# Wide products that nobody reads in the two node stages of a graph network kernel

### What does this kernel compute?

```python
# layer 0, head of the graph attention
h = (_layernorm(x).reshape(M, 256) @ W_gat)            # 256 -> 16
a_src, a_dst = (h * att_src).sum(-1), (h * att_dst).sum(-1)
...
# layer 1, router of eight experts
xn = (x - mu) * rsqrt(var + EPS) * gamma + beta
logits = xn @ Wr + br                                  # 256 -> 8
top_vals, top_idx = top_k(logits, 2)
```

### What was edited?

A helper issues products of the 128 x 128 zeros with a 512-column operand of zeros into a PSUM bank of their own. In both stages sixteen of them stand ahead of the first transposes (in the router behind the small transpose of gamma and beta), and three between the transposes of group g and the products of group g-1.

```diff
+def keep_warm(pe, c, ps, count):
+
+    for _ in range(count):
+        pe.matmul(ps[:], c.zeros_b[:], c.zeros_b[:].unsqueeze(1).broadcast_to([128, 4, 128]), start=True, stop=True)
...
 def block_gat_tables(nc, c, io):
...
+        ps_warm = m.ps("ps_warm", [128, 512])
...
+                keep_warm(pe, c, ps_warm, 16)
                 turn_group(pe, c, ps_turn, norm.xl_ready, turn_free, turned, 0)
                 pe.wait_ge(w_in, 48)
                 for g in range(1, len(NODE_GROUPS)):
                     turn_group(pe, c, ps_turn, norm.xl_ready, turn_free, turned, g)
+                    keep_warm(pe, c, ps_warm, 3)
                     product(g - 1)
                 product(len(NODE_GROUPS) - 1).then_inc(h_summed, 1)
...
 def block_router(nc, c, io):
...
+        ps_warm = m.ps("ps_warm", [128, 512])
...
                 pe.transpose(ps_affine[:, 0:2 * K], affine[:], c.ident[0:2 * K, 0:2 * K]).then_inc(affine_turned, 1)
+                keep_warm(pe, c, ps_warm, 16)
                 turn_group(pe, c, ps_turn, norm.xl_ready, turn_free, turned, 0)
                 pe.wait_ge(w_in, 32)
                 for g in range(1, len(NODE_GROUPS)):
                     turn_group(pe, c, ps_turn, norm.xl_ready, turn_free, turned, g)
+                    keep_warm(pe, c, ps_warm, 3)
                     product(g - 1)
                 product(len(NODE_GROUPS) - 1).then_inc(summed, 1)
```

### What did one profiled run look like?

One profiled execution on the slowest core, in us unless ns is written; L12 is line 12 of the kernel. 1 busy time (PEld: TensorE's weight loads), 2 busy tenths in 40 slices (PEclk: granted clock), 3 DMA queues, 4 the chain that ended last, 5 costly groups with the idle time before them and its releaser, 6 DMA issues. The chain is left out here.

```text
span 1816.7 us, 29009 instructions
## 1 busy us (share of the span) xinstructions
PE 1238.9 (68%) x8183; PEld 906.8 (50%) x8184; DVE 1270.8 (70%) x2900; ACT 336.4 (19%) x775; POOL 912.3 (50%) x914
## 2 busy tenths in 40 slices
PE   2567445888888489997163666766666646699990
PEld 0366343444444178996142333344444326699990
DVE  5966847999999667775825888866666675544444
ACT  1202200000000024443130111111111102244440
POOL 2000037777776046664027777777777720355540
PEclk9655557999999789999585898877777765799995
DMA  5043031121214024444649744344343327122227
GB/s 133 3 161 119 1 103 37 31 37 31 36 31 123 12 77 135 134 137 136 180 149 345 182 108 108 106 107 108 106 107 107 106 63 256 38 73 69 72 64 220
DMA packets 81807, 188.49 MB, mean 104 GB/s; under 512 B 20770, under 2 KB 38824, under 8 KB 81056
## 3 DMA queue, kind: packets, MB, share of 16 engines
q0 software_dynamic: 38960, 86.81, 18.5%
q1 hardware_dynamic: 42756, 100.68, 17.9%
HBM read 156.44 MB, written 31.39 MB: 103 GB/s over the span
## 5 line engine op out<-in xcount | busy, mean ns | idle before, releaser
L1664 POOL DMA_INDIRECT windows_ring<-z_table,tables_src_i x415 | 399.2, 962 | 175.6 <-issue 123.3
L1688 PE MATMUL windows_part<-windows_ring,windows_prob 128*125 128x257 f32 x830 | 318.4, 519 | 156.2 <-DVE windows_acc L1781 139.6
L1688 PEld LDWEIGHTS windows_part<-windows_ring,windows_prob 128*125 128x125 f32 x830 | 184.2, 249 | 290.1 <-issue 264.7
L893 POOL DMA_INDIRECT gat_edges_ring<-h_table,gat_edges_src_i x256 | 249.7, 975 | 88.1 <-issue 77.7
L935 PE MATMUL gat_edges_ps_sum<-gat_edges_payload,gat_edges_hi_hot 128*125 128x500 f32 x512 | 240.2, 625 | 60.3 <-DVE gat_edges_payload L1014 60.2
L1326 PEld LDWEIGHTS L_ffn_ps_h<-L_ffn_xs_t,L_ffn_w_now 128*128 128x128 f32 x1728 | 210.4, 194 | 17.1 <-DVE L_ffn_w_now L1391 6.1
L1326 PE MATMUL L_ffn_ps_h<-L_ffn_xs_t,L_ffn_w_now 128*128 128x128 f32 x1728 | 214.8, 278 | 5.5 <-DVE L_ffn_xs_t L1396 3.6
L1287 POOL DMA_INDIRECT L_ffn_xs<-x_rows,L_ffn_from_i x108 | 121.0, 1121 | 184.4 <-DVE L_ffn_to_i L1139 152.1
L1336 PE MATMUL L_ffn_ps_y<-L_ffn_w_all,L_ffn_hidden_s 128*128 x864 | 204.0, 379 | 0.0
L1298 POOL DMA_INDIRECT y_rows<-L_ffn_y,L_ffn_to_i x108 | 126.7, 1173 | 145.6 <-DVE L_ffn_y L1408 145.6
L935 PEld LDWEIGHTS gat_edges_ps_sum<-gat_edges_payload,gat_edges_hi_hot 128*125 128x125 f32 x512 | 100.2, 201 | 180.0 <-issue 115.1
(11 more groups left out here) (396 smaller groups left out, 1481.4 us busy)
## 6 DMA issues: line engine op xcount, KB each, us to landing
windows_dst_line<-dst_line_dram SPq DMA_DIRECT2D x24, 576.0 KB
gcn_hi_line<-hi_line_dram SPq DMA_DIRECT2D x26, 512.0 KB, 4.7
L_ffn_attr<-in_edge_attr_dram SPq DMA_DIRECT2D x50, 250.0 KB
L_ffn_w_all<-in_L_ffn_W_dram SPq DMA_DIRECT2D x24, 512.0 KB
gat_edges_hi_line<-hi_line_dram SPq DMA_DIRECT2D x32, 250.0 KB
windows_ring<-z_table,tables_src_i POOLq DMA_INDIRECT x415, 2.8
L_ffn_y_back<-y_rows SPq DMA_DIRECT2D x10, 560.0 KB
gat_edges_ring<-h_table,gat_edges_src_i POOLq DMA_INDIRECT x256, 2.4
```

The costliest lines, as they stand in the source:

```text
L893: pool.indirect_dma_start(ring[:, slot, u, :], None, c.h_table, at).then_inc(gathered[slot], 16)
L1664: pool.indirect_dma_start(ring[:, s, u, :], None, c.z_table, at).then_inc(gathered[s], 16)
L1688: ins = pe.matmul(part[bank][:, 0:D + 1], prob[:, half, u, :], ring[:, s, u, 0:D + 1], start=True, stop=True)
```

### How long did it take before?

| | |
|---|---|
| time, median of 3 runs | 1822.0 us (1820.07 to 1823.82) |
| the profiled execution's own time | 1818.5 us |
| its span | 1816.7 us |
| mean granted clock of TensorE | 0.795 |
| TensorE busy | 1238.9 us, 68% of the span |
| VectorE busy | 1270.8 us, 70% |
| transposes of the first node stage | 209.9 to 238.0 us |
| its products | 214.8 to 242.3 us |
| transposes of the router | 1497.6 to 1525.7 us |
| its products | 1502.5 to 1529.9 us |

### What happened to the run time?

New time over old: 0.9921, so faster.

| | before | with the change |
|---|---|---|
| time, median of 6 runs each | 1818.84 us (1812.88 to 1823.82) | 1804.27 us (1800.19 to 1810.04) |
| ratio, 95% interval | | 0.9921 [0.9901, 0.9942] |
| the profiled execution's own time | 1818.5 us | 1800.19 us |
| its span | 1816.7 us | 1798.4 us |
| mean granted clock | 0.795 | 0.812 |

What follows compares the result with a forecast made beforehand. The prediction took TensorE at half clock to bound both node stages; 8 us off the first and 7.5 off the router summed to -15.5 us, 1806 us, range 1799 to 1824.

Steps and rivals of the forecast that it cites:

- Main cause: Both node stages: TensorE sets the end, always busy at granted clock 0.50; one group of four columns takes 4.93 us.
- the rise to the leading sixteen: Start of both stages: sixteen dense wide products raise the clock within their at most 7.5 us.
- the three per group hold it: Each of six groups per stage: three wide products keep the clock up, a group taking 3.2 us on TensorE.
- The 10 us a stage: Each node stage: five periods save 1.5 us each and the last twenty products about 2 us, near 10 us.
- The price of a wide product: Both stages: 512 columns cost 0.47 us at the low clock and 0.23 us at the high level.
- The store behind the stage: First stage: the normalised rows' store starts only 2 to 3 us earlier, holding back the table store; 8 us counted.
- The router: 7.5 us forecast: Router: leading products delay the transposes by some 2.5 us, 7.5 us remain, and nothing behind catches on them.
- the last twenty products: End of each node stage: at the raised clock they save about 2 us.
- VectorE as the new limit: Both stages: with TensorE at 3.2 us a group, VectorE's 3.42 us a group becomes the limit.

### Why was the prediction right in sum and off in the first stage?

The forecast was 1806 us with 1799 to 1824, the measured median 1804.27 us (ratio 0.9921 [0.9901, 0.9942]). The closeness of the sum is in part luck. I had taken 15.5 us off 1822.0, the median of three runs; the median of six is 1818.84, from which the same 15.5 us lead to 1803.3. And of the 15.5 us the two stages gave only 12.4: the first 4.1 where I counted 8, the router 8.3 where I counted 7.5.

**Main cause: right, and shown.** The prediction said that TensorE sets the end of both node stages at half its clock, and that wide products would lift it to the high level. Behind their first transposes the two stages used to run at a granted clock of 0.50 although TensorE was 100% busy in them; with the change the clock is 1.00 in most of both, a group of transposes and products comes every 3.20 us instead of 4.93, and products are summed 6.1 us sooner in the first stage (38.5 to 32.4 us) and 8.3 us sooner in the router (38.4 to 30.1 us). With the same 34 products per stage in the same places but 8 columns wide, the clock stayed at 0.50 and the kernel was slower (1.0027 [1.0011, 1.0044]). The Trainium skill, TensorE: Matmul & The Clock Gate, section "What's actually happening", says that the default state is throttled and that activity releases the throttle. The trace of the leading wide products agrees: 0.50 in the first half of them in the first stage and 1.00 in the second half, and in the router 0.50 for fourteen of the sixteen. Being busy was not enough, though: with the leading sixteen alone TensorE was busy in every part of 26.5 us of the first stage, and the clock stayed at 0.50.

What kept the clock of these stages low in the kernel before is shown only in part. Neither fp32 nor a weight load for each product is enough to keep it low, as the experts of the kernel before have both, with wider products, and were at 1.00 from 1572 to 1580 us, with TensorE as busy. The lines of its page, with as many weight loads (PEld) as products (PE) of 128 columns:

```profile
L1326 PEld LDWEIGHTS L_ffn_ps_h<-L_ffn_xs_t,L_ffn_w_now 128*128 128x128 f32 x1728 | 210.4, 194 | 17.1 <-DVE L_ffn_w_now L1391 6.1
L1326 PE MATMUL L_ffn_ps_h<-L_ffn_xs_t,L_ffn_w_now 128*128 128x128 f32 x1728 | 214.8, 278 | 5.5 <-DVE L_ffn_xs_t L1396 3.6
```

What sets the two node stages apart is the products' 8 or 16 columns and the transposes, of 125 columns. No run takes the one without the other, so the share of each is open.

**Which part does the work.** The prediction gave the rise to the leading sixteen and the holding to the three per group. Holding by the three is shown, as the sixteen did not hold it. With the sixteen alone the clock fell again within two groups and the gain was not measurable (0.9991 [0.9977, 1.0005]). With the three alone it rose by itself at the second group that had them and stayed, for 0.9966 [0.9940, 0.9991]. By the times of the stages the three alone bring 3.2 + 5.1 = 8.3 of the 12.4 us; the sixteen ahead of them bring 0.9 us more at the end of the first stage, which can be chance, and 3.2 us in the router. The ratios put the share of the three lower (about 6 of 14 us), with intervals too wide to say how much; the profiled execution of the kernel with the three alone is also one of those with the highest granted clocks of its ten, and may show them too well.

**The step that failed: "the three per group hold it", in the first stage.** There the leading products ended before VectorE had the second group ready. TensorE was idle for 2.40 us between the transposes of the first two groups, and the clock fell to 0.50 from about 210.2 to 217.0 us, just as the first of the three-product sets began. With nine more wide products in that gap it stayed at 1.00 and the stage's products were done at 29.0 us instead of 32.4. The 10 us a stage that I had counted are there when the clock is held (38.5 - 29.0 = 9.5 us); the fall took 3.3 of them. What let the clock fall is narrowed down and not settled: it may be the pause itself or the 4.7 us from the last leading product to the first of the three. With the sixteen alone the clock of the router fell without any pause longer than 0.52 us, so missing wide products can do it by themselves; no run filled the gap with narrow ones. In the router of the changed kernel the leading products ran into the transposes, so no such gap arose.

**The price of a wide product: right.** I had bounded it at 0.47 us at the low level and 0.23 us at the high one; they came every 0.42 and about every 0.21 us.

**The store behind the stage: right in kind, too small with the clock held.** I took 2 us off the first stage since the store of the normalised rows holds back the table's store. It did go out only 2.65 us earlier, as I had counted. From 6.1 us at the products 4.1 us were left at the stage's end, so 2.0 us went there. With the gap filled it was 3.0 us: 9.5 at the products, 6.5 at the end. In the three traced kernels with a shortened first stage and the store in place, the next stage began 17.6 to 17.8 us behind the issue of that store. With the store moved to the next stage (and the gap filled) the stage ended 3.0 us earlier, and the time from the table's store to the next stage was back at 4.84 us, as before the change. So of the 3.9 us that the first stage fell short of its 8, the clock's fall is 2.3 (the end moved from 42.3 to 39.9 us with the gap filled), and 1.5 are the store, which would have taken 3.0 us instead of 2, and the 9.5 us in place of 10.

**The router: 7.5 us forecast, 8.3 measured, from terms that were off in both directions.** The leading products delayed the first transposes by 2.9 us (first group normalised at 1487.7, first transpose at 1490.68), close to the 2.5 counted. But the first products came only 1.0 us later, counted from the stage's start (11.7 instead of 10.7 us), since in the kernel before TensorE then waited for VectorE's second group and transposed it at half clock. The four full groups behind them saved 1.73 us each instead of 1.5, the next one 1.1. And the last twenty products, which no wide ones follow, took 2.89 instead of 4.21 us, so 1.3 us less and not 2: the clock fell to 0.50 again while they ran, as it did in the first stage (2.94 us). The gain reached the experts behind the router whole: from the router's first load to their first gather it was 66.8 us before and 58.5 after.

**VectorE as the new limit: wrong in the changed kernel.** I had expected groups every 3.42 us at VectorE's pace. TensorE was behind from the start of both stages (by its slow group in one, by the leading products in the other), so it caught up at its own 3.20 us and was 100% busy from 218 to 228 us. Only with the gap filled did groups of the first stage come at 3.41 us.

**The rest of the measured gain.** The two stages explain 12.4 us; the ratio says 14.4, with an interval of about 10.5 to 18 us. The two agree within it; where the other 2 us would come from, no trace shows. The 18.3 us between the two profiled spans contain 4.2 us in untouched code ahead of the first stage, whose length varied by as much between executions.

### What carries over to other kernels?

A busy TensorE is not a fast one: look at the granted clock of each stage before counting its instructions, above all in a stage of transposes and narrow products, since it can stay at half clock while it is 100% busy. Products that nobody reads pay if they are wide, stand in each period of the loop, and cost less than the higher clock gives back (here three took 0.65 us of a group that shrank from 4.93 to 3.20 us); test the loop's part and the leading part by themselves, as here the loop's part worked alone and the leading part showed no clear gain. Fill the idle time that follows the leading ones with wide products too, and see what else ends the stage, here a store in the same queue, before counting the whole gain.

### What did the runs show of the hardware?

- The clock stayed at 0.50 through 26.5 us in which TensorE was busy without a break (the kernel with the leading sixteen alone, 213.5 to 240 us: transposes of 125 columns and products of 16). Three products of 512 columns per group changed that, three of 8 columns didn't. Busy time alone wasn't enough. Products of 128 columns in fp32, each with its own weight load, ran at 1.00 in the experts of the kernel before.
- The clock fell behind a pause of only 2.40 us, with transposes on both sides of it (the first stage of the changed kernel, at about 210.2 us). It also fell without such a pause, in transposes and products of 8 columns whose longest gap was 0.52 us (the router with the leading sixteen alone, at about 1506.9 us).
- Three wide products behind eight transposes lifted it, and each time at the second such group: in the first stage of the changed kernel (the groups at 210.00 and 215.97 us) and in that of the kernel with the three alone (214.87 and 221.07 us). With sixteen in a row the rise came after eight products in one stage and after fourteen in another, so the same code can differ by more than 1 us from this alone.
- At the low level the leading products came every 0.42 us, at the high level about every 0.21 us; eight transposes took 1.91 and 1.05 us, sixteen narrow products 3.38 and 1.82 us. So products of 8 or 16 columns also gain almost the whole factor of two from the clock.
